# Position rows of all heads made once, first operands loaded chunk by chunk, experts ranked per chunk

## What was changed

Position rows of eight heads at a time are made by ScalarE early in the first layer, stored to DRAM (`position_rows`), and loaded with the other operand rows. The first two heads' operands are loaded per chunk, and the first pair's tiles wait for their chunk. The chunks of a pair are taken in the order 0, 1, 2, 3. Experts are ranked per chunk, in five operations each, and the sorting chain is issued two operations a step. The transposes and matmuls of the output biases move from steps 1 to 23 to steps 17 to 39, the first expert block from step 84 to 92. The banks are as before.

```diff
-ORDER = (0, 3, 1, 2)
+ROWS8 = POS * H // 2
+ORDER = (0, 1, 2, 3)
...
-FIRST_BLOCK, EVERY = 84, 20
+FIRST_BLOCK, EVERY = 92, 20
...
-TURN_AT = {chunk_end(m) - 1 + (3, 4, 5, 3)[m % NC]: m for m in range(NC * PAIRS)}
-HEADS_AT = {chunk_end(m) - 1 + LEAD + (15, 11, 11, 11)[m % NC]: m for m in range(NC * PAIRS)}
+TURN_AT = {chunk_end(m) - 1 + 5: m for m in range(NC * PAIRS)}
+HEADS_AT = {chunk_end(m) - 1 + LEAD + 11: m for m in range(NC * PAIRS)}
...
-        QV = ops32[:, 0:2048].rearrange("p (m n) -> p m n", m=4)
-        QR = ops32[:, 2048:4096].rearrange("p (m n) -> p m n", m=4)
-        QP = ops32[:, 4096:7168].bitcast(BF16).rearrange("p (m j n) -> p m j n", m=4, j=3)
+        QV = pr32[:, 0:2048].rearrange("p (m n) -> p m n", m=4)
+        QR = yt32.rearrange("p (m n) -> p m n", m=4)
+        QP = [... for part in (w2flat[...], TG[...]) for m in range(2)]
+        PROWS = [w2flat[0:ROWS8, 2 * WQG + 1024 * n:2 * WQG + 1024 * n + 1024].bitcast(BF16) for n in range(2)]
+        all_rows = nc.dram_tensor("position_rows", (2, ROWS8, 2, S), BF16, kind="Internal").ap()
...
@@ SyncE
             for r in range(0, SLOTS * BLOCKS // P, 2):
                 sp.dma_start(x_rows[...], NAUGHT...).then_inc(rows_zero, 16)
+            for n in range(4):
+                sp.wait_ge(rows_made, n + 1)
+                sp.dma_start(all_rows[n // 2, :, n % 2, :], PROWS[n % 2]).then_inc(rows_kept[n % 2], 16)
...
-            with sp.Fori(0, NC) as c:
-                for m in range(4):
-                    side, half = m // 2, m % 2
-                    sp.wait_ge(qk_p2, 4 * c + m + 1)
-                    sp.dma_start(parts[...], QP[:, m, :, :]).then_inc(parts_out[m], 16)
             def load(h):
+                sp.dma_start(OPS[0:POS, h % 4, :, :], all_rows[...]).then_inc(opa_in[h // 2 % 2], 16)
...
-            for m in range(4):
-                sp.wait_ge(parts_out[m], 16 * NC)
-            load(0)
-            load(1)
+            sp.wait_ge(rows_kept[0], 32)
+            sp.wait_ge(rows_kept[1], 32)
+            for c in range(NC):
+                cols = slice(CH * c, CH * c + CH)
+                for m in range(4):
+                    side, half = m // 2, m % 2
+                    sp.wait_ge(qk_p2, 4 * c + m + 1)
+                    sp.dma_start(parts[side, :, half * P:half * P + P, cols]..., QP[m]).then_inc(parts_out[m], 16)
+                sp.wait_ge(parts_out[0], 16 * c + 16)
+                sp.wait_ge(parts_out[2], 16 * c + 16)
+                for h in range(2):
+                    sp.dma_start(OPS[0:POS, h, :, cols], all_rows[0, POS * h:POS * h + POS, :, cols]).then_inc(first_in[c], 16)
+                    for side in range(2):
+                        row = POS
+                        for first, parts_of, times_of in LOADS[side]:
+                            ...
+                            sp.dma_start(OPS[row:row + rows, h, side, cols], src).then_inc(first_in[c], 16)
+                            row += rows
             sp.wait_ge(memset_done, 11)
             for h in range(4):
                 sp.dma_start(OPS[ROWS_A:ROWS_B, h, 1, :]..., ONEB...).then_inc(ones_in, 16)
+            for m in range(4):
+                sp.wait_ge(parts_out[m], 16 * NC)
             load(2)
             load(3)
...
@@ GpSimd
-            def rows(h):
-                for side in range(2):
-                    pool.tensor_tensor(OPS[0:POS, h % 4, side, :], POSR[:, side, :],
-                                       SCL[:, side, h:h + 1].broadcast_to([POS, S]), ALU.mult).then_inc(opa_rows, 1)
...
-                    rows(2 * p + 2)
-                    rows(2 * p + 3)
...
@@ ScalarE
             for k in range(KK):
                 act.wait_ge(ffn_t, k + 1)
                 act.activation(FH[:, k, :], PS[6 + k][:, 0:D], ACT.Copy).then_inc(ffn_h, 1)
+            act.wait_ge(scl, 6)
+            act.wait_ge(cast_in, 32)
+            for n in range(4):
+                if n >= 2:
+                    act.wait_ge(rows_kept[n % 2], 16)
+                act.activation(PROWS[n % 2], POSR[:, n % 2, :], ACT.Copy, scale=SCL[:, n % 2, n // 2:n // 2 + 1])\
+                    .then_inc(rows_made, 1)
             for c in range(NC - 1):
                 front(c + 1)
...
-            first_of(0)
-            first_of(1)
...
@@ VectorE
+            def rank(c):
+                ...
+                dve.tensor_tensor(RIVAL, other, own, ALU.is_gt).then_inc(ranked, 1)
+                dve.tensor_tensor(EQUAL, other, own, ALU.is_equal).then_inc(ranked, 1)
+                dve.tensor_tensor(EQUAL, EQUAL, lower, ALU.mult).then_inc(ranked, 1)
+                dve.tensor_tensor(RIVAL, RIVAL, EQUAL, ALU.add).then_inc(ranked, 1)
+                dve.tensor_reduce(RANK[:, tiles, :], RIVAL, AX.X, ALU.add).then_inc(ranked, 1)
...
-                if 3 <= n < 18:
-                    slots(n - 3)
+                for k in (2 * n, 2 * n + 1):
+                    if k < SORTED:
+                        sort(k)
...
@@ TensorE, score_a
+                if p == 0 and tile == OFF[c]:
+                    pe.wait_ge(first_in[c], 16 * 14)
                 if tile % PER_PAIR == 0:
-                    pe.wait_ge(opa_in[p % 2], 16 * 12 * (p // 2 + 1))
-                    if p >= 2:
-                        pe.wait_ge(opa_rows, 4 * p - 4)
-                    else:
-                        pe.wait_ge(first_rows, 4 * p + 4)
+                    wait(pe, opa_in[p % 2], 16 * 14 * ((p + 1) // 2))
...
+                if tile == WIDE:
+                    pe.wait_ge(sorting, SORTED)
```

More of the change, by code:

```diff
@@ L90 @@
 END_PAIRS = [2 * c + r for c in ORDER for r in range(2)]
+MARKED, GAP, PLACED, EXPERTS_KNOWN, WEIGHED, SORTED = 1, 6, 19, 22, 28, 29
 END_AT = {650: 0, 655: 1, 661: 2, 665: 3, 675: 4, 679: 5}
-ADD_AT = {FIRST_BLOCK + EVERY * BLOCKS + 28 + 3 * n: t
+ADD_AT = {FIRST_BLOCK + EVERY * BLOCKS + 24 + 3 * n: t
           for n, t in enumerate([2 * q + r for q in END_PAIRS for r in range(2)])}
 GATHERS = 6
+BIAS_AT = {17 + 2 * k: k for k in range(NC + NT // 2)}
 BANK7 = sorted([(n, 0, m) for n, m in TURN_AT.items()] + [(n, 1, m) for n, m in HEADS_AT.items()]
@@ L126, in build @@
         WO1 = sb("WO1", [P, KK, D])
[L127 to L132, removed]
+        POSR = sb("POSR", [ROWS8, 2, S], BF16)
+        PICK = sb("PICK", [ROWS8, 2, 4])
+        SLB = sb("SLB", [ROWS8, 2])
+        SLR = sb("SLR", [ROWS8, 2])
+        SLP = sb("SLP", [ROWS8, 3, 2], BF16)
+        SCL = sb("SCL", [ROWS8, 2, 2])
         MASK = sb("MASK", [P, 4, P], BF16)
@@ L223, in build @@
         RAW_LAST = [STG[:, 0:1024], STG[:, 1024:2048]]
[L225 to L227 removed]
+        QV = pr32[:, 0:2048].rearrange("p (m n) -> p m n", m=4)
+        QR = yt32.rearrange("p (m n) -> p m n", m=4)
+        QP = [part.bitcast(BF16).rearrange("p (m j n) -> p m j n", m=2, j=3)[:, m] for part in
+              (w2flat[:, 2 * WQG:2 * WQG + 1536], TG[:, :, :, :].rearrange("p a b n -> p (a b n)")[:, 0:1536])
+              for m in range(2)]
+        RIVAL = u32[:, 512:768].rearrange("p (t e f) -> p t e f", t=TC, e=E)
+        EQUAL = u32[:, 768:1024].rearrange("p (t e f) -> p t e f", t=TC, e=E)
+        PROWS = [w2flat[0:ROWS8, 2 * WQG + 1024 * n:2 * WQG + 1024 * n + 1024].bitcast(BF16) for n in range(2)]
         parts = nc.dram_tensor("qk_parts", (2, 3, D, S), BF16, kind="Internal").ap()
+        all_rows = nc.dram_tensor("position_rows", (2, ROWS8, 2, S), BF16, kind="Internal").ap()
         x_rows = nc.dram_tensor("x_rows", (SLOTS * BLOCKS, 2 * D), F16, kind="Internal").ap()
@@ L276, in build @@
             sem("y_ready"), sem("ye_ps"), sem("ye_copied"), sem("carry"), sem("ot_ps"))
-        hot, count_ps, chain, slots_done, xr_high, xr_low = (
-            sem("hot"), sem("count_ps"), sem("chain"), sem("slots_done"), sem("xr_high"), sem("xr_low"))
+        count_ps, sorting, xr_high, xr_low = (
+            sem("count_ps"), sem("sorting"), sem("xr_high"), sem("xr_low"))
+        rows_made, ranked = sem("rows_made"), sem("ranked")
+        rows_kept = [sem("rows_kept0"), sem("rows_kept1")]
+        first_in = [sem(f"first_in{c}") for c in range(NC)]
         half_added = sem("half_added")
@@ L378, in rows_out @@
                         "j (q t) -> j q t", q=TC), MT[3 * TC * j:3 * TC * j + 3 * TC, m % 2, :]).then_inc(mrow[m % NC], 16)
-            for m in range(4):
-                sp.wait_ge(parts_out[m], 16 * NC)
-            load(0)
-            load(1)
+            sp.wait_ge(rows_kept[0], 32)
[5 more added lines that the diff above has]
+                    sp.wait_ge(qk_p2, 4 * c + m + 1)
+                    sp.dma_start(parts[side, :, half * P:half * P + P, cols].rearrange("j f t -> f j t"),
+                                 QP[m]).then_inc(parts_out[m], 16)
+                sp.wait_ge(parts_out[0], 16 * c + 16)
[5 more added lines that the diff above has]
+                        for first, parts_of, times_of in LOADS[side]:
+                            rows = HD * parts_of * times_of
```

(181 more changed lines are left out.)

127 lines of the change are left out of this document (36 added, 91 removed).

## The computation

```python
xn = _layernorm(x)
qkv = xn @ qkv_w.T + qkv_b                      # 16 heads of 16
rel = (pos[None, :] - pos[:, None])
bias = alibi_slopes[:, None, None] * rel
scores = jnp.where(causal, einsum('bqhd,bkhd->bhqk', q, k) / sqrt(16) + bias, NEG)
s = softmax(scores) @ v ... @ out_w.T + out_b
logits = xn @ gate_w.T + gate_b
top_vals, top_idx = jax.lax.top_k(logits, 2);  routing = softmax(top_vals)
out = sum over e of (glu(xn @ w1[e].T + b1[e]) @ w2[e].T + b2[e]) * we
x = x + s * silu(out)
```

## Where the time went without the edit

| what | value |
|---|---|
| time before, median of 3 | 996.53 us (993.31 to 997.96) |
| the profiled execution: time, span | 991.49 us, 989.6 us |
| TensorE matmul busy | 809.1 us (82%) |
| VectorE busy | 636.8 us (64%) |
| ScalarE busy | 499.5 us (50%) |
| GpSimd busy | 314.6 us (32%) |
| TensorE busy, 212 to 231 us | 0.33 us |
| TensorE and VectorE busy, 231 to 257 us | 23.93 and 24.25 us |
| TensorE busy, 274 to 860 us | 531.39 us of 586 |
| stores of zeros into `x_rows` | 23 of 256 KB, 3.4 us each to land |

### Its profile

How to read it: one execution, slowest core, us unless ns; L and a number is a source line. 1 busy time by engine, 2 the same in 40 slices (tenths; PEclk the granted TensorE clock), 3 DMA queues, 4 the chain that set the end, 5 groups by cost and what they waited for, 6 DMA issues and landing times.

```text
span 989.6 us, 13782 instructions
## 1 busy us (share of the span) xinstructions
PE 809.1 (82%) x4909; PEld 390.1 (39%) x4910; DVE 636.8 (64%) x1197; ACT 499.5 (50%) x1030; POOL 314.6 (32%) x363
## 2 busy tenths in 40 slices
PE   4584669906779989998999999999999895878996
PEld 2242354504224444444444444444444431223443
DVE  5999997565746666676566667566666664863121
ACT  2342317852546555656565665565665562546241
POOL 2766863141740060042006006002400625420111
PEclk9797979957779999999999999999999997979695
DMA  9401302332222234325223522521452112112000
GB/s 324 161 0 65 106 22 85 128 118 77 103 94 60 54 88 96 97 57 107 64 64 100 105 65 70 103 79 41 124 93 54 57 46 75 49 33 86 22 32 33
DMA packets 72392, 80.03 MB, mean 81 GB/s; under 512 B 33561, under 2 KB 56020, under 8 KB 72196
## 3 DMA queue, kind: packets, MB, share of 16 engines
q1 hardware_dynamic: 67660, 68.84, 25.3%
q0 software_dynamic: 3296, 8.62, 2.8%
q10 hardware_dynamic: 1368, 1.70, 0.6%
HBM read 34.22 MB, written 26.74 MB: 62 GB/s over the span
## 4 chain that ended last, share of the span: by engine, by line
PE 55%; DVE 24%; issue 8%; DMA 4%; ACT 3%; POOL 3%; SPq 1%; another core or an unknown queue 1%; POOLq 0%; ACTq 0%; DVEq 0%
PE bank L1466 13%; PE bank L1424 11%; DVE PM L1163 10%; PE bank L1444 8%; PE bank L1361 5%; PE bank L1371 4%; PE bank L1481 3%; DVE PR L960 3%; PE bank L1508 2%; DMA OPS<-qk_parts 2%; DVE YT L1062 2%; PE bank L1256 1%; PE bank L1427 1%; DMA qk_parts<-OPS 1%; POOL XT L580 1%
## 5 line engine op out<-in xcount | busy, mean ns | idle before, releaser
L1163 DVE TENSOR_REDUCE PM<-bank 128x1 f32<-128x512 f32 (+3 forms) x640 | 369.7, 607 | 234.1 <-PE bank L1427 142.0
L811 ACT ACTIVATE PR<-bank 128x512 f32<-128x512 f32 (+3 forms) x640 | 332.0, 536 | 323.7 <-PE bank L1444 151.9
L1424 PE MATMUL bank<-OPS 108*128 108x512 bf16 (+3 forms) x640 | 231.6, 366 | 79.8 <-DVE PM L1163 40.0
L1444 PE MATMUL bank<-OPS 111*128 111x512 bf16 (+3 forms) x640 | 229.9, 361 | 7.5 <-ACT PR L811 3.6
L1466 PE MATMUL bank<-PR,VS 128*17 128x512 f32 (+3 forms) x1280 | 160.2, 552 | 0.7 <-ACT PR L811 0.4
L540 POOL TENSOR_TENSOR NP<-NM,NIL 128x8 bf16<-128x8 f32 x32 | 6.5, 203 | 448.7 <-DVE NM L1171 447.3
L1424 PEld LDWEIGHTS bank<-OPS 108*128 108x128 bf16 x640 | 64.5, 101 | 202.5 <-DVE PM L1163 128.9
L1361 PE MATMUL bank<-WB 128*128 128x256 f16 x552 | 90.7, 272 | 0.0
L527 POOL TENSOR_TENSOR OPS<-POSR,SCL 12x2048 bf16<-12x2048 bf16 x24 | 87.8, 3681 | 7.6 <-PE bank L1447 7.6
L1444 PEld LDWEIGHTS bank<-OPS 111*128 111x128 bf16 x640 | 64.0, 100 | 47.1 <-ACT PR L811 17.1
L1361 PEld LDWEIGHTS bank<-WB 128*128 128x128 f16 x552 | 49.5, 99 | 44.6 <-issue 22.3
(11 more groups left out here) (187 smaller groups left out, 980.6 us busy)
## 6 DMA issues: line engine op xcount, KB each, us to landing
qk_parts<-OPS SPq DMA_DIRECT2D x16, 384.0 KB, 3.6
OPS<-qk_parts SPq DMA_DIRECT2D x32, 192.0 KB
x_rows<-PR SPq DMA_DIRECT2D x23, 256.0 KB, 3.4
WB<-W1H SPq DMA_DIRECT2D x23, 256.0 KB, 2.4
WB<-W1L SPq DMA_DIRECT2D x23, 256.0 KB, 2.4
WB<-in_w SPq DMA_DIRECT2D x23, 256.0 KB, 2.7
y_rows<-XT SPq DMA_DIRECT2D x23, 256.0 KB, 2.2
OPS<-qk_parts SPq DMA_DIRECT2D x32, 128.0 KB
```

Source lines behind the costliest of these rows:

```text
L811: act.activation(PR[:, tile % RING, off:CH], PS[2 + tile % 2][:, off:CH], ACT.Exp).then_inc(b_exped, 1)
L1163: dve.tensor_reduce(PM[:, c % 2, j, xq, gg:gg + 1], bank[:, 0:width], AX.X, ALU.max).then_inc(a_reduced, 1)
L1424: last = mm(bank[:, 0:width], OPS[0:ROWS_A, h % 4, 0, P * (TC * a + xq):P * (TC * a + xq) + P], OPS[0:ROWS_A, h % 4, 1, CH * gg:CH * gg + ...
L1444: last = mm(bank[:, off:CH], OPS[0:ROWS_B, h % 4, 1, P * k:P * k + P], OPS[0:ROWS_B, h % 4, 0, CH * b + off:CH * b + CH], start=True, stop ...
```

## Measured

The edit cost 1.7% of the run time.

The changed kernel takes 1009.83 us (median of 10 runs, 1006.33 to 1012.58), before 994.14 us (10 runs): a ratio of 1.0168, interval 1.0130 to 1.0206. It is slower by 1.7%.

The account below looks back on a forecast made before the run. The path was taken as bound by the Q and K hand-over through DRAM, with SyncE's issues pacing the changed one. Sum: 996.5 + 8 (hand-over) + 8 (front) - 7 (gains), about 1005 us; predicted 1004, range 974 to 1020.

Parts of the forecast that it names:

- slower the likelier side at 0.48: Whole kernel: chances 0.48 slower, 0.14 within 0.5%, 0.38 faster by over 0.5%.
- 8 us lost in front: First layer: ScalarE makes four position rows and waits for stores behind 23 stores of zeros; 8 us beyond 9.41 of play.
- 8 us lost at the hand-over: Projections to second score pass: 56 loads instead of 12 on SyncE's queue; maxima leave near 264 instead of 256.34.
- 7 us gained: Later first expert block saves most of a 5.23 us wait, and ranking ahead 2 us; together 7 us off.
- the price of an issue on SyncE's queue: Hand-over: 0.87 to 1.03 us an issue, so some 20 us a chunk with four stores and 14 loads.
- The 5.23 us wait ahead of the first block: At the first expert block: moving it later may save most of this 5.23 us wait.
- ranking the experts ahead: Expert ranking: doing it ahead may save 2 us.
- The rival, 980 us if an issue costs 0.6 us: SyncE's queue keeps up, some 18 us won ahead of the second pass, about 980 us; 0.38 for faster by over 0.5%.

## Review

### Why the prediction was right on the sign and the time, and wrong on the cause

The prediction was 1004 us, range 974 to 1020, slower the likelier side at 0.48; measured 1009.83. The main cause of the slowdown was not in it.

**What was not foreseen: a wait in every middle pair of the main loop.** A pair of heads has 80 tiles; pairs and tiles count from 0. The main cause of the slowdown is that in each pair the operand loads of the next one, 14 on SyncE's queue, stand there ahead of the third chunk's maxima, the operand rows that the second score pass needs soon. The second transfer of the maxima landed 11.65 us after its issue, TensorE idled 2.40 us before the first matmul that reads them, and its granted clock fell after the wait (0.83 on average in the next 10 us). In the traces the five pairs 1 to 5 take 449.0 us instead of 422.6. With the maxima issued by ScalarE alone they take 432.5 us, the clock stays at 1.00, and the ratio to before falls from 1.0168 to 1.0058. The 9.9 us that remain lie in the other tiles of a pair, some 2 us a pair, and went only with the order of the chunks put back. The prediction counted these loads where they are first used, ahead of the loop, and its sum has no term for the loop itself.

The edit that makes this wait is a mere list of numbers, the order of the chunks: by it the third chunk's maxima fall due seven steps after the loads and are used 15 steps after that. With the order put back the maxima went out ahead of the loads, yet nothing was won: TensorE then waited 3.39 us in the same place for an expert block's weights, and the kernel took 1033.14 us, some of it in two waits that stay unexplained (11.99 and 10.75 us). For the diff also moves the fetch of those weights from just ahead of the loads to ten steps behind them, eight by the later first block and two because a fetch is now issued 16 steps ahead of its block and not 18. Both put back together were not tried.

**That the sum met the time is in part luck.** It had 8 us lost in front, 8 us lost at the hand-over and 7 us gained. The traces have 7.2 and 6.8 us lost there and none of the 7 us gained. The loop's 26.4 us, of which the sum has nothing, were cut to 8.5 by 11.0 us won in pair 0 and 6.9 us won behind tile 480, which it has not either.

**The front: 8 us forecast, 7.2 measured, the mechanism as forecast.** ScalarE makes four position rows ahead of the first layer's second chunk and waits 4.07 us for a store behind the stores of zeros; that chunk's projections start at 46.85 us instead of 39.68. With the making of the rows spread over the first two chunks they start at 41.48 and the ratio is 1.0102, with an interval that reaches 1.0151. With the maxima issued by ScalarE as well the ratio is 1.0003 (0.9976 to 1.0030): these two waits make up the net loss. What else the change lost, at the hand-over and in the order of the chunks, its gains in pair 0 and behind tile 480 pay for.

**The hand-over from the projections to the second score pass: 8 us lost forecast, 6.8 measured (14.0 us at its first exponential, less the 7.2 us of the front), for another reason.** The step that failed is the price of an issue on SyncE's queue, taken as 0.87 to 1.03 us from the twelve long loads and four small ones of before, 20 us a chunk, so that the maxima would leave late. The short loads cost 0.67 us each (14 in 9.3 us) and a chunk 15.8 us, so the maxima left at 248.86 and not at 264, earlier than the 256.34 of before. The hand-over was still late: scoring began 9.6 us earlier (its first row maximum at 221.5 us, before 231.1), but from there through 44 tiles to the first exponential it took 52.9 us instead of 29.3. The windows show TensorE idle for 8.48 of 25 us and then busy for 21.90 of 25 us at a granted clock of 0.50, the 1.2 GHz level (start:end, length, busy of TensorE, its weight loads, VectorE, ScalarE and GpSimd with their counts, clock, share and rate of transfers):

```profile
225.00:250.00 25.00, 16.52 (x58) 6.29 (x58) 19.07 (x54) 3.31 (x7) 13.63 (x24) 0.64 0.34 107
250.00:275.00 25.00, 21.90 (x54) 9.68 (x54) 9.89 (x18) 5.00 (x9) 13.65 (x15) 0.50 0.30 108
```

The eight pairs of bias tiles, moved to steps 25 to 39, ran there at 2.07 us for four matmuls where before they took 1.03, and two waits without a named releaser (4.92 and 5.62 us) stood in the same stretch. Which of these would have to go to win the time back was not tried. Pair 0 then took 79.3 us instead of 90.3 and gave 11 us back; what in the change does that was not isolated.

**The 7 us of gains did not come.** The 5.23 us wait ahead of the first block was read as that block's. It ends at 292.7 us, near step 65, and the block starts at step 84; it has no named releaser, and its like is in the changed kernel too (3.59 us at 287.11). No gain from ranking the experts ahead is seen: its last chunk ran slower on VectorE, beside GpSimd (last section).

**The rival, 980 us if an issue costs 0.6 us,** had its condition nearly met (0.67 us) and failed all the same: the maxima left 7.5 us earlier than before, but the 44 tiles of the first pass took longer, the second pass began 14.0 us later and not 18 us earlier, and the loop lost 26.4 us.

**What stays open:** 6.9 us were won behind tile 480, where before had lost time in its last pair; the part of the change that does it was not isolated. Nor was it looked into why the order costs some 2 us in the other 70 tiles of a pair.

The Trainium skill, in DMA: Bandwidth & Descriptors, section Queues, rings and completion order, says that SyncE and ScalarE each have one ring of their own on each of the same 16 transfer engines, that a ring is consumed in order, and that an engine turns between rings packet by packet. By that rule, small maxima behind large loads wait on the same ring and not on another; the traces agree (11.65 us to land from SyncE; from ScalarE the last packet ran 6.3 us after the issue, and no wait of TensorE).

### What to carry to other kernels

A queue is an order: before loads, stores or compute steps are moved by a few steps, list for each burst of large transfers what is issued behind it on the same queue and when that is needed, in the steady loop first, since a wait there is paid once an iteration (26.4 us in five pairs here, wait and order together). Try a small urgent transfer on a queue that carries no bulk; here that alone took the ratio from 1.0168 to 1.0058. When an engine off the path takes on work ahead of a stage, count also the transfers that it waits for (4.07 us here).

### What the runs showed of the hardware that was not expected

Some of VectorE's small operations on SBUF took three times as long while GpSimd ran its tensor operations. A ranking operation of the changed kernel with two inputs, first with GpSimd idle, then beside it, and a reduction with one input beside it, which took the same 0.42 us as with GpSimd idle (214.74); then GpSimd:

```profile
213.82 0.42 DVE L1064 TENSOR_TENSOR U<-U,PR 128x256 f32<-128x256 f32 x1
216.78 1.26 DVE L1064 TENSOR_TENSOR U<-U,PR 128x256 f32<-128x256 f32 x1
...
219.38 0.42 DVE L1068 TENSOR_REDUCE U<-U 128x32 f32<-128x256 f32 x1
```

```profile
216.44 8.56 POOL L573 TENSOR_TENSOR XT<-ACC,XT 128x512 f16<-128x512 f32 x7
```

The Trainium skill, GPSIMD Engine Reference, section 1. Specifications (the row on SBUF interfaces), names a contention of the two engines for VectorE instructions with two SBUF inputs; the traces agree, with 0.42 and 1.26 us for two inputs and 0.42 us beside GpSimd for one.
